# Eight-core two-layer block: last dense units by halves of the tokens, first products by halves, x in two transfers, first casts on ScalarE, fillers between transposes

## The chip, the cores and the metric

The kernel runs as one program on the 8 cores (two dies of four) of one Trainium2 chip. The cores don't exchange data. The metric is device time in microseconds of the slowest core.

## The reference, cut to what matters

x is 2 x 1024 tokens of width 128. Six residual steps follow each other, each behind a layer norm without weights:

```
x = x + 0.5 * L0_ffn(ln(x))     # 8 experts, top 2 by sigmoid gates, exact gelu, 128 -> 512 -> 128
x = x + L0_attn(ln(x))          # causal, 16 heads of 8
x = x + 0.5 * L0_ffn(ln(x))     # the same weights again
x = x + 0.5 * L1_ffn(ln(x))     # softmax over 8 experts; experts 1 to 7 share perturbed weights
x = x + L1_attn(ln(x))          # causal, 16 heads of 64, each core has 4 heads
x = x + 0.5 * L1_ffn(ln(x))     # each core ends with a quarter of its sequence
```

where for a dense step, per expert e,

```
h = gelu(u @ W1[e] + b1[e]);  out += gate[:, e] * (h @ W2[e] + b2[e])
```

The perturbed weights of L1 need the 5% smallest and largest magnitudes, which a binary search finds beside the first three steps.

## The kernel before, in words

Four cores take one sequence of 1024 tokens (8 tiles of 128), and all four repeat the same dense work on it. Instructions are written out by hand for each engine in its own order, with semaphores between the engines; there is no scheduler. The steps are called moe 0, attention 0 (`a0`), moe 1, mix 0 (`m0`), attention 1 (`a1`) and mix 1 here.

Every step begins with the same chain over two halves ("chunks", c0 and c1) of 512 tokens:

- VectorE (`norm_vector`): statistics of each tile (L309; L302 where `norm_early` takes the first half ahead), aggregates (L312), nine small steps on 128x8 numbers (L315 to L327), then eight tiles u (L329), each of which raises `norm_u`.
- TensorE (`transpose_tensor`): `keep_warm` issues some products of 512 columns that nobody reads (L335), then eight transposes of u (L344), each of which waits for its tile.
- ScalarE (`split_scalar`) copies each transposed half from PSUM as uT (float32, only before moe) and as uH (float16); VectorE (`split_vector`, L363) writes the rest uL. A product is then three float16 products, L286, L287 and L288 (`three`).
- In a moe step TensorE computes the gates out of uT (L646, 8 columns each) ahead of the first product, and waits there for seven small loads (`load.gate`).

A dense step is a loop over units (expert, quarter of the 512 hidden features): 32 in a moe step, 8 in a mix step. `hidden(n)` is six matmuls of 512 columns into two PSUM banks, ScalarE applies gelu (L510), `outputs(n)` is eight float32 products (L474, two instructions each) into a bank for each half; hidden runs two units ahead of outputs. After an expert's last unit VectorE adds the two halves, weighted, to x (`combine`, L541). The last expert's combines stand ahead of the next norm, with the first half's statistics between them.

GpSimd splits the experts' first weights wf into `slot_hi` (a cast, L422) and `slot_lo` (L424). Ahead of attention 1 it writes constants (L1747, L1750, L1752). SyncE issues all loads from one queue, x first, then the first two experts, the seven gate loads, and others.

Of the kernel before, what the change touches and what calls it, by code (L numbers as in the profile page):

```python
# [22 lines left out]
ACT = mybir.ActivationFunctionType  # L23
AX_X = mybir.AxisListType.X

P = 128
# [81 lines left out]
def build(nc, a):  # L108
    with ExitStack() as ctx:
# [88 lines left out]
        load = sems("load", "x gate mix brow l0 a1 own rows")  # L198
# [139 lines left out]
        def transpose_tensor(pe, n, src, warm=0):  # L338
# [3 lines left out]
            for t in range(n.tk.tiles):  # L342
# [3 lines left out]
                if t % per == per - 1:  # L346
                    i.then_inc(n.tr, 1)

# [66 lines left out]
        def split_gpsimd(pool, f):  # L415

            for e in range(E0):
# [4 lines left out]
                nc.gpsimd.tensor_copy(slot_hi(e), wf[:, e % 2, :]).then_inc(split.hi, 1)  # L422
# [3 lines left out]
        def ffn_gpsimd(pool):  # L426

            perturb_gpsimd(pool, 0, len(PERTURB))

# [10 lines left out]
        def ffn_tensor(pe, f, ne, tk, weights, bias, search=None, gate=(), ready=None):  # L440

            def hidden(n):
# [11 lines left out]
                for c in range(tk.chunks):  # L454
                    m = three(pe, hidden_bank(n, tk)[:, c, :], (hH[:, w], hL[:, w]),
                              (uH[:, tk.columns(c)], uL[:, tk.columns(c)]), True, True)
                m.then_inc(f.h1, 1)

            def outputs(n):
# [6 lines left out]
                for c in range(tk.chunks):  # L466
# [15 lines left out]
            for n in range(units):  # L482
# [9 lines left out]
                outputs(n)  # L492
# [33 lines left out]
        def ffn_vector(dve, f, ne, tk, xs, bias, search=None, gate=(None, None), last_step=None, few=False):  # L526
# [5 lines left out]
            def combine(e, c):  # L532

                dve.wait_ge(f.y, tk.chunks * (FC * e + FC - 1) + c + 1)
# [1209 lines left out]
        def attn1_gpsimd(pool, n):  # L1744

            for h in range(PAIR):
                nc.gpsimd.memset(sq1[DH1 * h:DH1 * (h + 1), 1 - h, :], 0.0).then_inc(n.spare, 1)  # L1747
                pool.wait_ge(n.spare, h + 1)
            for v_ in range(2):
# [212 lines left out]
        def _(sp):  # L1962
            sp.dma_start(x[:, :, :], a["x"].rearrange("(t p) d -> p t d", p=P)).then_inc(load.x, 16)
# [40 lines left out]
        def _(pool):  # L2004
# [15 lines left out]
            nc.gpsimd.memset(v0[:, :, :, DH0:DH0 + 1], 1.0).then_inc(const.vone, 1)  # L2020
            split_gpsimd(pool, moe[0].f)
# [12 lines left out]
        def _(pe):  # L2034
# [4 lines left out]
            for k in (0, 1):  # L2039
                m = moe[k]  # L2040
                transpose_tensor(pe, m.n, u, (16, 22)[k])
                moe_gate_tensor(pe, m.n, m.g)
                pe.wait_ge(m.n.lo, m.n.c0 + m.n.tk.chunks)
                ffn_tensor(pe, m.f, E0, EVERY, moe_weights, bias_tensor(pe, m.f, m.g, E0, EVERY, b2_0), search_tensor(pe, k),
                           ready=lambda e: (loaded(k, e), (split.lo, e + 1 if k == 0 else E0)))
                if k == 0:
                    transpose_tensor(pe, norm["a0"], u, 22)
# [3 lines left out]
            for k in (0, 1):  # L2051
                m = mix[k]
                transpose_tensor(pe, m.n, u, (26, 10)[k])
                pe.wait_ge(m.n.lo, m.n.c0 + m.n.tk.chunks)
                pe.wait_ge(ptb.lo, 1)
                ffn_tensor(pe, m.f, E1, m.n.tk, mix_weights, bias_tensor(pe, m.f, m.g, E1, m.n.tk, b2_1),
                           gate=mix_gate_tensor(pe, m.n2, m.g))
                if k == 0:
                    transpose_tensor(pe, norm["a1"], u, 26)
# [134 lines left out]
```

## Time and profile before

| | |
|---|---|
| median of 3 runs | 577.55 us (576.47 to 577.55) |
| the profiled execution | 576.99 us, span 575.3 us on its slowest core (core 3) |
| spans of the 8 cores | 566.6 to 575.3 us |
| mean granted TensorE clock of the cores | 0.922 to 0.939 |
| TensorE busy | 506.0 us (88%) |
| VectorE busy | 350.8 us (61%) |
| ScalarE busy | 298.9 us (52%) |
| GpSimd busy | 126.5 us (22%) |

The span runs from a core's first instruction to its last; the profiled execution's own time lies 1.7 us above it. Times in the rows further down are microseconds from the span's start. A granted clock of 1.00 is 2.4 GHz and one of 0.50 is 1.2 GHz.

### The profile page before, as it was taken

What the parts mean: (1) busy time and instruction counts of PE and PEld (TensorE: products, weight loads), DVE (VectorE), ACT (ScalarE), POOL (GpSimd) and SP (SyncE); (2) the same over time, 40 slices, a digit from 0 to 9 for tenths busy, and PEclk for the clock granted to TensorE, in tenths of its full rate; (3) what the DMA queues carried; (4) which work ended last, traced back from release to release, by engine and by line L of the source; (5) the groups of instructions that cost most, each with busy time, mean ns of one, the idle gap of its engine ahead of it and who ended that gap; (6) DMA issues with size and microseconds to landing.
All of it is one profiled execution on the core that took longest, in us unless ns stands there. A gap on an engine that the chain in (4) does not pass through costs nothing.

```text
span 575.3 us, 10288 instructions; the slowest of 8 cores (566.6 to 575.3 us)
## 1 busy us (share of the span) xinstructions
PE 506.0 (88%) x4056; PEld 323.6 (56%) x4056; DVE 350.8 (61%) x978; ACT 298.9 (52%) x437; POOL 126.5 (22%) x177
## 2 busy tenths in 40 slices
PE   5999999988777887888979999999989976869886
PEld 2687878774322232333346877787648732546755
DVE  5745565566787787863075567552462467688553
ACT  0556556631457566657616656563146032747825
POOL 5211152000002222212100000008731133447300
PEclk8699999998998799988898999999979877879998
DMA  8822221111000000000000111100040004022000
GB/s 163 249 80 74 75 93 38 38 36 38 0 2 1 1 1 3 1 2 1 1 0 2 38 38 38 36 2 10 10 92 2 1 5 105 2 55 58 3 1 9
DMA packets 12226, 20.21 MB, mean 35 GB/s; under 512 B 3209, under 2 KB 5906, under 8 KB 12050
## 3 DMA queue, kind: packets, MB, share of 16 engines
q1 hardware_dynamic: 12178, 19.55, 12.5%
q8 instruction: 32, 0.52, 0.4%
q14 instruction: 16, 0.13, 0.1%
HBM read 12.04 MB, written 4.33 MB: 28 GB/s over the span
## 4 chain that ended last, share of the span: by engine, by line
PE 71%; DVE 15%; ACT 9%; issue 3%; DMA 1%; ACTq 0%; DVEq 0%
PE psum L474 23%; PE psum L286 8%; PE psum L287 8%; PE psum L288 7%; PE psum L890 6%; ACT arena L998 4%; PE psum L845 3%; DVE mx L1820 2%; PE psum L870 2%; DVE mx L1063 2%; DVE u L329 1%; DVE x L541 1%; PE psum L344 1%; PE psum L601 1%; PE psum L876 1%
## 5 line engine op out<-in xcount | busy, mean ns | idle before, releaser
L474 PE MATMUL psum<-ws,arena 128*128 128x128 f32 x1024 | 128.3, 280 | 0.4 <-DVE x L541 0.2
L474 PEld LDWEIGHTS psum<-ws,arena 128*128 128x128 f32 x1024 | 123.4, 194 | 6.9 <-issue 1.8
L510 ACT ACTIVATE arena<-psum,b 128x1024 f32<-128x1024 f32 (+1 forms) x80 | 83.4, 1046 | 67.3 <-PE psum L288 67.1
L1063 DVE TENSOR_REDUCE mx<-psum 128x8 f32<-128x1024 f32 x72 | 85.5, 1221 | 21.8 <-PE psum L870 16.5
L998 ACT ACTIVATE arena<-psum 128x1024 f32<-128x1024 f32 x72 | 71.4, 1025 | 34.5 <-PE psum L845 34.2
L541 DVE SCALAR_TENSOR_TENSOR x<-psum,gw,x 128x128 f32<-128x128 f32 x144 | 39.1, 343 | 39.9 <-PE psum L474 39.5
L1040 POOL TENSOR_SCALAR_AFFINE_SELECT arena<-arena 128x256 f32<-128x256 f32 x64 | 26.0, 406 | 168.9 <-ACT arena L998 168.9
L287 PE MATMUL psum<-uH,ws 128*128 128x512 f16 x128 | 50.8, 397 | 0.0
L286 PE MATMUL psum<-uH,ws 128*128 128x512 f16 x128 | 50.7, 396 | 0.0
L288 PE MATMUL psum<-uL,ws 128*128 128x512 f16 x128 | 50.5, 395 | 0.0
L890 PE MATMUL psum<-arena 128*32 128x384 f32 (+3 forms) x480 | 42.3, 464 | 0.0
L870 PE MATMUL psum<-arena 32*128 32x128 f16 (+2 forms) x336 | 28.2, 268 | 13.4 <-ACT arena L998 11.1
L1199 DVE TENSOR_TENSOR below<-psum,rank 128x4 f32<-128x4 f32 x31 | 5.0, 162 | 54.3 <-PE psum L1265 53.4
L335 PE MATMUL psum<-identb 128*128 128x512 bf16 x134 | 32.4, 398 | 3.0 <-POOL maskt L2014 3.0
L845 PE MATMUL psum<-arena 32*128 32x512 f16 (+3 forms) x192 | 29.6, 352 | 5.3 <-ACT arena L998 2.6
L1726 ACT ACTIVATE arena<-psum 128x512 f32<-128x512 f32 x36 | 21.7, 602 | 21.9 <-PE psum L1545 21.7
L356 ACT ACTIVATE uH<-psum 128x512 f16<-128x512 f32 (+1 forms) x11 | 6.4, 578 | 50.3 <-PE psum L344 50.3
L1186 ACT ACTIVATE miss<-key_in,edge 128x512 f16<-128x512 uint16 x32 | 22.7, 712 | 15.7 <-DVE edge L1221 15.7
L1186 ACT ACTIVATE miss<-m2a,edge 128x512 f16<-128x512 uint16 x32 | 22.7, 712 | 13.2 <-DVE edge L1221 13.2
L845 PEld LDWEIGHTS psum<-arena 32*128 32x128 f16 x192 | 7.3, 93 | 37.4 <-issue 18.2
L870 PEld LDWEIGHTS psum<-arena 32*128 32x128 f16 x336 | 11.8, 96 | 27.4 <-ACT arena L998 16.8
L1820 DVE TENSOR_REDUCE mx<-psum 128x1 f32<-128x512 f32 (+3 forms) x48 | 23.8, 550 | 4.8 <-PE psum L1517 4.8
(301 smaller groups left out, 945.0 us busy)
## 6 DMA issues: line engine op xcount, KB each, us to landing
kept<-ws SPq DMA_DIRECT2D x8, 512.0 KB, 4.5
ws<-kept SPq DMA_DIRECT2D x8, 512.0 KB, 3.2
arena<-arena SPq DMA_DIRECT2D x24, 128.0 KB, 2.3
arena<-in_W SPq DMA_DIRECT2D x8, 256.0 KB, 5.7
ws<-in_W SPq DMA_DIRECT2D x8, 256.0 KB, 5.3
arena<-in_PJ SPq DMA_DIRECT2D x2, 512.0 KB, 6.0
x<-in_x SPq DMA_DIRECT2D x1, 512.0 KB, 3.9
arena<-mrow SPq DMA_DIRECT2D x20, 2.0 KB
```

The source lines that it names most:

```text
L286: pe.matmul(out, lH, rH, start=start, stop=False, skip_group_check=skip)
L287: pe.matmul(out, lL, rH, start=False, stop=False, skip_group_check=skip)
L288: return pe.matmul(out, lH, rL, start=False, stop=stop, skip_group_check=skip)
L474: m = nc.tensor.matmul(b[:, t * D:(t + 1) * D], fh[:, n % HB, r], wo[:, w], start=q == 0 and t == 0, stop=q == FC - 1 and t == tk.per_chun ...
L510: nc.scalar.activation(dst, pre, func, bias=bias).then_inc(f.act, 1)
L541: m = nc.vector.scalar_tensor_tensor(out=xs[:, tt, :], in0=out_bank(e, c, tk)[:, t * D:(t + 1) * D], scalar=gw[:, e, tt:tt + 1], in1=xs[:, ...
L845: m = nc.tensor.matmul(o_[:, at:at + w_], k0[r, g, kt * P:(kt + 1) * P], q0[r, g, q:q + w_], start=True, stop=True)
L870: m = nc.tensor.matmul(o_[:, j * CH + c_:j * CH + c_ + nb * P], q0[r, g, t * P:(t + 1) * P], k0[r, g, k0_ * P:(k0_ + nb) * P], start=first ...
L890: m = nc.tensor.matmul(bank[6 + qc][32 * j:32 * j + 32, q:q + w_], v0[:, kt, HG * g + j, :], probs_of(g, j // 2, h)[:, j % 2, c:c + w_], s ...
L998: nc.scalar.activation(probs_of(g, hp, h).rearrange("p j n -> p (j n)"), slot0("s", v), ACT.Exp, scale=float(DH0) ** -0.5).then_inc(n.exp, 1)
L1063: nc.vector.reduce_max(mx0[:, b % 2, :, at:at + 3 * step + 1:step], o_.rearrange("p (j s n) -> p j s n", j=2, n=P), AX_X).then_inc(n.mxd, 1)
L1186: nc.scalar.activation(miss[:, j, :].bitcast(F16), keys(r, j), ACT.Sign, scale=-1.0, bias=edge[:, part:part + 1], accum_out=cnt[:, j:j + 1 ...
```

## The change

Nothing is computed differently; orders, waits and some transfers are.

1. `ffn_tensor`: the outputs of the last two units of a dense step with two halves come half by half (both units' first half, then both units' second half), and the combine of the last expert waits for them accordingly.
2. `hidden(0)` waits for uL of each half just ahead of that half, where both were waited for ahead of the call.
3. x is loaded in two transfers, and the first norm takes the first half's statistics as soon as that is there.
4. The casts of the first two experts' weights stand on ScalarE, ahead of its first copies out of PSUM. GpSimd begins its part of the split only when the first norm's eighth tile is written.
5. Between two transposes of a call TensorE issues a product of 256 columns into bank 3 that nobody reads (7 in each call but the last), and the first call has 22 products in `keep_warm` instead of 16.
6. GpSimd's constants of attention 1, but for the first two, wait for that norm's eighth tile.

```diff
-        load = sems("load", "x gate mix brow l0 a1 own rows")
+        load = sems("load", "x x2 gate mix brow l0 a1 own rows")
...
-        def transpose_tensor(pe, n, src, warm=0):
+        def transpose_tensor(pe, n, src, warm=0, between=False):
...
+                if between and t < n.tk.tiles - 1:
+                    nc.tensor.matmul(bank[3][:, 0:2 * P], identb[:, :],
+                                     identb[:, :].unsqueeze(1).to_broadcast([P, 2, P]), start=True, stop=True)
...
-                nc.gpsimd.tensor_copy(slot_hi(e), wf[:, e % 2, :]).then_inc(split.hi, 1)
+                if e >= 2:
+                    nc.gpsimd.tensor_copy(slot_hi(e), wf[:, e % 2, :]).then_inc(split.hi, 1)
...
+        def first_halves_scalar(act):
+
+            for e in range(2):
+                act.wait_ge(wraw[e], 16)
+                nc.scalar.activation(slot_hi(e)[:, 0:DFF], wf[:, e, 0:DFF], ACT.Copy).then_inc(split.hi, 1)
...
                 for c in range(tk.chunks):
+                    if n == 0:
+                        pe.wait_ge(n_.lo, n_.c0 + c + 1)
                     m = three(pe, hidden_bank(n, tk)[:, c, :], (hH[:, w], hL[:, w]),
...
-                outputs(n)
+                if tk.chunks == 1 or n < units - 2:
+                    outputs(n)
+            if tk.chunks > 1:
+                for c in range(tk.chunks):
+                    for n in (units - 2, units - 1):
+                        outputs(n, (c,))
...
-                dve.wait_ge(f.y, tk.chunks * (FC * e + FC - 1) + c + 1)
+                if e == ne - 1 and tk.chunks == NCH:
+                    dve.wait_ge(f.y, NCH * (FC * ne - 2) + 2 * (c + 1))
+                else:
+                    dve.wait_ge(f.y, tk.chunks * (FC * e + FC - 1) + c + 1)
...
+            pool.wait_ge(norm["a1"].u, norm["a1"].u0 + T)
             for v_ in range(2):
                 nc.gpsimd.memset(v1[:, v_, :, :, DH1:DH1 + 1], 1.0).then_inc(n.ones, 1)
...
-            sp.dma_start(x[:, :, :], a["x"].rearrange("(t p) d -> p t d", p=P)).then_inc(load.x, 16)
+            rows = a["x"].rearrange("(t p) d -> p t d", p=P)
+            sp.dma_start(x[:, 0:TPC, :], rows[:, 0:TPC, :]).then_inc(load.x, 16)
+            sp.dma_start(x[:, TPC:, :], rows[:, TPC:, :]).then_inc(load.x2, 16)
...
+            pool.wait_ge(moe[0].n.u, moe[0].n.u0 + T)
             split_gpsimd(pool, moe[0].f)
...
-                transpose_tensor(pe, m.n, u, (16, 22)[k])
+                transpose_tensor(pe, m.n, u, (22, 22)[k], True)
                 moe_gate_tensor(pe, m.n, m.g)
-                pe.wait_ge(m.n.lo, m.n.c0 + m.n.tk.chunks)
...
-                    transpose_tensor(pe, norm["a0"], u, 22)
+                    transpose_tensor(pe, norm["a0"], u, 22, True)
...
-                transpose_tensor(pe, m.n, u, (26, 10)[k])
-                pe.wait_ge(m.n.lo, m.n.c0 + m.n.tk.chunks)
+                transpose_tensor(pe, m.n, u, (26, 10)[k], k == 0)
...
-                    transpose_tensor(pe, norm["a1"], u, 26)
+                    transpose_tensor(pe, norm["a1"], u, 26, True)
...
+                if k == 0:
+                    first_halves_scalar(act)
                 split_scalar(act, m.n, True)
...
-                norm_vector(dve, m.n, x, u, (load.x, 16) if k == 0 else done[2])
+                if k == 0:
+                    norm_early(dve, m.n, x, (load.x, 16))
+                    norm_vector(dve, m.n, x, u, (load.x2, 16), TPC)
+                else:
+                    norm_vector(dve, m.n, x, u, done[2])
```

On TensorE, the program's start before (psum, identb, u, uT, uH and uL as above, ws the expert weights, cT the gates' weights; brackets name the semaphores that an instruction waits for):

```order
L335 MATMUL psum<-identb 128x512 x15
L344 MATMUL psum<-ident,u 128x128 [waits norm_u] x8
L646 MATMUL psum<-cT,uT 128x8 [waits norm_full,load_gate]
...
L646 MATMUL psum<-cT,uT 128x8 [waits norm_full]
...
L286 MATMUL psum<-uH,ws 128x512 [waits split_lo,wload0,norm_lo]
```

and the same place now:

```order
L335 MATMUL psum<-identb 128x512 x21
L344 MATMUL psum<-ident,u 128x128 [waits norm_u]
L349 MATMUL psum<-identb 128x256
L344 MATMUL psum<-ident,u 128x128 [waits norm_u]
...
L668 MATMUL psum<-cT,uT 128x8 [waits norm_full,load_gate]
...
L286 MATMUL psum<-uH,ws 128x512 [waits norm_lo,split_lo,wload0]
L287 MATMUL psum<-uH,ws 128x512
L288 MATMUL psum<-uL,ws 128x512
L286 MATMUL psum<-uH,ws 128x512 [waits norm_lo]
```

Six more leading products and a filler behind each of seven transposes stand there, and the second half of `hidden(0)` has its own wait.

On ScalarE, the start before:

```order
L355 ACT_TABLE_LOAD [waits norm_tr]
L355 ACTIVATE uT<-psum 128x512 [waits const_ident]
L356 ACTIVATE uH<-psum 128x512
L355 ACTIVATE uT<-psum 128x512 [waits norm_tr]
...
L653 ACTIVATE ga<-psum 128x64 [waits g0_z]
```

and now (arena holds wf):

```order
L438 ACT_TABLE_LOAD [waits wraw0]
L438 ACTIVATE ws<-arena 128x512 [waits const_ident]
L438 ACTIVATE ws<-arena 128x512 [waits wraw1]
L358 ACTIVATE uT<-psum 128x512 [waits norm_tr]
L359 ACTIVATE uH<-psum 128x512
```

The table load and two casts moved ahead of the first copy, and both wait for loads of weights.

On GpSimd, the constants of attention 1 before:

```order
L1747 MEMSET arena 64x1024 [waits f2_x]
L1747 MEMSET arena 64x1024 [waits t1_spare]
L1750 MEMSET arena 128x16 [waits t1_spare]
L1752 MEMSET arena 1x2048 [waits t1_ones]
```

and now:

```order
L1769 MEMSET arena 64x1024 [waits f2_x]
L1769 MEMSET arena 64x1024 [waits t1_spare]
L1773 MEMSET arena 128x16 [waits norm_u,t1_spare]
L1775 MEMSET arena 1x2048 [waits t1_ones]
```

The third and all behind it wait for the norm's tiles.

## Rows read from the trace of the kernel before

**Rows 1.** The page, the chain that ended last, its shares by engine.

```profile
PE 71%; DVE 15%; ACT 9%; issue 3%; DMA 1%; ACTq 0%; DVEq 0%
```

**Rows 2.** Timeline of the start: start, duration, engine, line, operation, count, idle before.

```profile
3.00 5.76 PE L335 MATMUL psum<-identb 128*128 128x512 bf16 x16 [3.00 <-POOL maskt L2014]
...
15.10 3.55 PE L646 MATMUL psum<-cT,uT 128*128 128x8 f32 x16 [1.09 <-ACT uT L355]
18.50 0.59 PE L286 MATMUL psum<-uH,ws 128*128 128x512 f16 x1
...
4.78 1.64 DVE L309 BATCH_NORM_STATS2 bn<-x 128x6 f32<-128x128 f32 x8 [2.83 <-DMA x<-in_x]
...
7.66 1.00 DVE L320 SCALAR_TENSOR_TENSOR nrm<-nrm 128x8 f32<-128x8 f32 x1
...
9.91 3.57 DVE L329 TENSOR_SCALAR u<-x,mv,nrm 128x128 f32<-128x128 f32 x8
...
13.06 1.28 ACT L355 ACT_TABLE_LOAD   x1 [13.06 <-PE psum L344]
...
7.48 1.16 POOL L424 TENSOR_TENSOR ws<-arena,ws 128x512 f16<-128x512 f32 x1
10.01 0.61 POOL L422 CAST ws<-arena 128x512 f16<-128x512 f32 x1 [1.37 <-DMA arena<-in_W]
```

**Rows 3.** Timeline of the start, SyncE's queue: the last gate load.

```profile
6.16 0.43 SPq L1969 DMA_DIRECT2D br<-in_br  x1
```

**Rows 4.** DMA issues of 2.8 to 6.7 us: KB each, us to landing.

```profile
ws<-in_W SPq DMA_DIRECT2D x1, 256.0 KB, 8.1
```

**Rows 5.** Windows on TensorE: length, busy (count), granted clock, DMA share, GB/s.

```profile
18.50:24.40 5.90, 5.90 (x15) 0.50 0.95 344
...
140.50:143.90 3.40, 2.73 (x7) 0.50 0.02 5
...
300.90:307.70 6.80, 6.80 (x22) 0.50 0.01 2
...
420.40:427.20 6.80, 5.86 (x14) 0.50 0.82 175
...
464.80:471.60 6.80, 5.16 (x15) 0.50 0.00 0
```

**Rows 6.** Timeline of the end of moe 0 and the norm of attention 0.

```profile
115.77 1.95 PE L474 MATMUL psum<-ws,arena 128*128 128x128 f32 x16
...
130.73 1.13 DVE L541 SCALAR_TENSOR_TENSOR x<-psum,gw,x 128x128 f32<-128x128 f32 x4 [4.11 <-PE psum L474]
...
131.37 4.91 PE L335 MATMUL psum<-identb 128*128 128x512 bf16 x22
...
132.69 1.11 DVE L541 SCALAR_TENSOR_TENSOR x<-psum,gw,x 128x128 f32<-128x128 f32 x4
...
137.23 2.14 DVE L329 TENSOR_SCALAR u<-x,mv,nrm 128x128 f32<-128x128 f32 x8
```

**Rows 7.** Timeline of the start of moe 1.

```profile
300.08 2.72 PE L646 MATMUL psum<-cT,uT 128*128 128x8 f32 x16
...
303.08 1.28 ACT L501 ACT_TABLE_LOAD   x1
...
305.48 1.11 ACT L510 ACTIVATE arena<-psum,b 128x1024 f32<-128x1024 f32 x1 [0.90 <-PE psum L288]
```

**Rows 8.** Timeline of the start of mix 0.

```profile
419.46 0.68 DVE L363 TENSOR_TENSOR uL<-psum,uH 128x512 f16<-128x512 f32 x1
...
421.34 0.61 PE L286 MATMUL psum<-uH,m1H 128*128 128x512 f16 x1 [1.42 <-DVE uL L363]
```

**Rows 9.** Timeline of the start of attention 1.

```profile
462.28 3.51 DVE L329 TENSOR_SCALAR u<-x,mv,nrm 128x128 f32<-128x128 f32 x8
...
463.05 1.83 POOL L1752 MEMSET arena<- 1x2048 f16 x1
...
470.62 1.11 ACT L1682 ACTIVATE arena<-psum,bqs 64x1024 f16<-64x1024 f32 x1 [3.56 <-PE psum L288]
```

More of the change, by code:

```diff
@@ L438, in build, with ffn_tensor @@
         AHEAD_UNITS = 2
-        def ffn_tensor(pe, f, ne, tk, weights, bias, search=None, gate=(), ready=None):
+        def ffn_tensor(pe, f, ne, n_, weights, bias, search=None, gate=(), ready=None):
+            tk = n_.tk
             def hidden(n):
@@ L457, in hidden, with outputs @@
                 m.then_inc(f.h1, 1)
-            def outputs(n):
+            def outputs(n, chunks=range(tk.chunks)):
                 e, q = divmod(n, FC)
@@ L465, in outputs @@
                 w = slice(q * D, (q + 1) * D)
-                for c in range(tk.chunks):
+                for c in chunks:
                     if c == 0:
@@ L2040, in _ @@
                 m = moe[k]
-                transpose_tensor(pe, m.n, u, (16, 22)[k])
+                transpose_tensor(pe, m.n, u, (22, 22)[k], True)
                 moe_gate_tensor(pe, m.n, m.g)
-                pe.wait_ge(m.n.lo, m.n.c0 + m.n.tk.chunks)
-                ffn_tensor(pe, m.f, E0, EVERY, moe_weights, bias_tensor(pe, m.f, m.g, E0, EVERY, b2_0), search_tensor(pe, k),
+                ffn_tensor(pe, m.f, E0, m.n, moe_weights, bias_tensor(pe, m.f, m.g, E0, EVERY, b2_0), search_tensor(pe, k),
                            ready=lambda e: (loaded(k, e), (split.lo, e + 1 if k == 0 else E0)))
                 if k == 0:
-                    transpose_tensor(pe, norm["a0"], u, 22)
+                    transpose_tensor(pe, norm["a0"], u, 22, True)
                     pe.wait_ge(norm["a0"].lo, norm["a0"].c0 + NCH)
@@ L2052, in _ @@
                 m = mix[k]
-                transpose_tensor(pe, m.n, u, (26, 10)[k])
-                pe.wait_ge(m.n.lo, m.n.c0 + m.n.tk.chunks)
+                transpose_tensor(pe, m.n, u, (26, 10)[k], k == 0)
                 pe.wait_ge(ptb.lo, 1)
-                ffn_tensor(pe, m.f, E1, m.n.tk, mix_weights, bias_tensor(pe, m.f, m.g, E1, m.n.tk, b2_1),
+                ffn_tensor(pe, m.f, E1, m.n, mix_weights, bias_tensor(pe, m.f, m.g, E1, m.n.tk, b2_1),
                            gate=mix_gate_tensor(pe, m.n2, m.g))
                 if k == 0:
-                    transpose_tensor(pe, norm["a1"], u, 26)
+                    transpose_tensor(pe, norm["a1"], u, 26, True)
                     pe.wait_ge(norm["a1"].lo, norm["a1"].c0 + NCH)
```

## The prediction

> **What bounds the kernel now.** I read the chain of work that ended last first. TensorE carries most of it and VectorE most of what is left [rows 1]: in the dense steps products follow one another without a gap, so there nothing is to be had. The time that an edit of order can move lies between the steps, where the chain runs from TensorE's last output through VectorE's combines and norm to the transposes, ScalarE's copies, and back. I therefore read the timelines of these places engine by engine, and then TensorE's granted clock around them.
>
> The start is the longest such place. VectorE begins the statistics when x is there, at 4.78, writes the first tile at 9.91, and needs 3.57 for the eight tiles. One step of 128x8 numbers took 1.00 and ended when GpSimd's subtraction of 7.48 ended, and GpSimd's next cast falls among the tiles [rows 2]. The same eight tiles took 2.14 with GpSimd idle [rows 6]. ScalarE then loads a table, 1.28, that stands behind its wait for the transposes. The gates take 3.55, and the first product starts at 18.50 [rows 2]. It starts at a granted clock of 0.50, which lasts until 24.4 [rows 5].
>
> The clock is the second thing to see. In the four later norms that the change touches, TensorE has leading products, then a gap, transposes at the pace of the tiles, and a gap until uL is ready. In each of these the clock fell, and the first products behind it ran at 0.50: 140.5 to 143.9, 300.9 to 307.7, 420.4 to 427.2, 464.8 to 471.6 [rows 5].
>
> The third is the order at a step's end: the first combine starts at 130.73, the second half's only at 132.69, and its half was ready before that, since leading products already run from 131.37 [rows 6]. VectorE, which does combine, statistics, combine, statistics, sets the time here.
>
> **The change part by part.** All sums are on core 3, the slowest.
>
> *Start.* x in two transfers: the first half's statistics, 4 x 0.205 = 0.82, go ahead of the second half's landing, which I put at 0.2 later than now (bounds 0 and 0.47, about one issue of the queue, whose rows are 0.43 long [rows 3]). With GpSimd held back, the slow step loses 0.83. So the first tile comes at 9.91 - 0.82 - 0.83 + 0.2 = 8.5, the last at 10.6. TensorE is later than that: 16 leading products end at 8.76 [rows 2], six more of 0.22 (4.91 / 22, [rows 6]) end at 10.1. Transposes and fillers, 0.11 for half of such a product's columns, then follow until about 11.9. ScalarE has the table behind it, but must wait for the second expert's weights, which land at 10.0 [rows 2], and cast them, about 0.6; it is free at 10.7, and the first half's uT is there at about 11.6, where it was there at 15.1. Its cost there is nearly nothing because the transposes end no sooner. If that load came later, each microsecond would go straight onto the start.
>
> What ends last now is another wait: the gates also need seven small loads. The last is issued at 6.16 [rows 3], and now 0.5 later. A transfer of weights in the same queue, issued ahead of all seven, took 8.1 [rows 4]. It was issued before 3.4 and landed at about 11, so they land behind 11.0; at the same 8.1 the last one lands at 14.8. I take 12.5, since they are small and stand right behind it. With the gates at 2.72, as in moe 1 [rows 7], the first product starts at 15.3 instead of 18.50: **-3.2** (bounds -0.2, with 14.8 and the slow gates of 3.55, and -4.2). GpSimd's held subtraction is ready at 10.6 + 1.2 = 11.8 and costs nothing.
>
> The slow stretch behind it was 5.9, worth 2.95 at full clock [rows 5]. The six extra products and seven fillers keep TensorE at work until 11.9; then come a gap and gates of 8 columns. In moe 1 the clock fell during just such gates [rows 5, 7]. I take half: **-1.5** (bounds 0 and -2.95).
>
> *Ends of moe 0, moe 1 and mix 0.* The first half's last outputs are complete one half unit sooner, 8 of the 16 instructions of a unit, which take 1.95 [rows 6], so 0.9. The second half's come when they did. VectorE's first combine and statistics then fit ahead of the second combine, and the norm starts 0.9 sooner, three times: **-2.7** (bounds -1.5 if part of it is taken by the second half's outputs, and -3.3). TensorE's leading products of 4.9 still end ahead of the first tile, so they don't eat it: 131.37 + 4.91 = 136.3 against 137.23 + 0.3 - 0.9 = 136.6.
>
> *Fillers in four later norms.* Where the tiles come every 2.14 / 8 = 0.27 [rows 6], a transpose of about 0.13 and a filler of 0.11 fit into that, so they delay nothing. If all tiles were ready they would cost 7 x 0.11 = 0.75 a call, at half clock twice that. What they may bring is the clock. Attention 0: 2.73 busy at 0.50, so at most 1.4; I take **-1.0**. Moe 1: first products from 302.8 to 307.7, at most 2.5, but gelu's table, behind the gates' exponential, is loaded only at 303.08 + 1.28 and the first gelu can't end before 305.7, so at most 2.0; with the gates in the way **-1.0**. Mix 0: 421.34 to 427.2 [rows 5, 8], at most 2.9; **-2.3**. Attention 1: the first copy out of PSUM waits for six products, at 0.43 against 0.22, so at most 1.3 of the stretch gets through [rows 5, 9]; **-1.2**. The lower bound of each is nothing.
>
> Here a rule speaks against the change. The Trainium skill, "TensorE: Matmul & The Clock Gate", Part 4 on the transpose, says that a transpose doesn't count as work that keeps the full clock. By that rule only the fillers' 0.75 of some 2.15 would count, and the falls would stay. By this rule, the trace agrees so far: in attention 0 nothing but transposes and gaps stands between the end of the leading products at 136.3 [rows 6] and the fall at 140.5 [rows 5]. With fillers between them no row here shows it.
>
> *First product by halves.* In mix 0 the first half's uL is there at 420.14 [rows 8], the product starts at 421.34. Its first three matmuls, 0.65 at full clock, move ahead of the second wait: **-0.65** (bounds 0 and -1.2). In the moe steps the gates end behind both halves of uL: nothing.
>
> *Attention 1.* The eight tiles took 3.51 against 2.14, beside GpSimd's constants [rows 6, 9]. With these behind the tiles: **-1.4** (bounds 0 and -1.6). The constants then end at about 467, and need to be there only for ScalarE's and TensorE's work behind 470.62 [rows 9]: nothing.
>
> *Sum.* -3.2 - 1.5 - 2.7 - 1.0 - 1.0 - 2.3 - 1.2 - 0.65 - 1.4 = -15.0. Against the profiled execution's 576.99 that is 562.0; the median of the runs lies 0.56 above it, so **562.6**.
>
> **The rivals.**
>
> *The clock falls all the same.* Speaking for it: the gaps around the transposes stay, 1.4 ahead of the first product [rows 8]. Against: 0.11 of each 0.27 between tiles turns from idle to busy, and the gap ahead of the transposes closes. Then the terms -1.5, -1.0, -1.0, -2.3 and -1.2 go and the start keeps 2.4 of its 3.2: 7.2 gained, 569.8 to 570.3; I say 570.
>
> *The gate loads land late.* At 14.8, the start brings 0.9 instead of 3.2, and TensorE stands idle from 11.9 for 3 and starts at half clock: 3.8 less, 566.4. For it: the transfers' engines are still busy to 0.95 at 18.5 to 24.4 [rows 5]; against: the loads are small.
>
> *Everything stays hot and the start goes by its lower bound*: -4.2 - 2.95 - 2.7 - 1.4 - 2.0 - 2.9 - 1.3 - 0.65 - 1.4 = -19.5, so 558.
>
> *Slower.* ScalarE stands in front of the second expert's weights. It landed at 10.0 [rows 2] and is needed by 10.7; each microsecond behind that is a microsecond of the whole. The point from which it decides is a landing at 10.7 + 15 = 26, or at 18 when the clock falls too. At 27 it would give 579. Against it: one more issue is 0.43 long, and the bytes ahead are the same.
>
> *The change does nothing.* This would need VectorE's norm not to be what is waited for; the timeline names it at each place, so I give it almost nothing.
>
> **How the numbers follow.** Forecast, 559.5 to 566: 0.60. Clock falls all the same, 567 to 572: 0.20. Late gate loads: 0.08. All hot, under 559.5: 0.07. Slower: 0.03. Nothing: 0.02. A measurement of this kernel tells 0.2%, 1.2 us, from no change. Faster is 0.95, same 0.02, slower 0.03. The range of 8 in 10 leaves out part of the hot case and the slow ones and takes in the fallen clock up to 570: 558.5 to 570.
>
> **What would show it.** In the profile after: the first product at about 15.3, with TensorE's gate waiting for a load and not for uT; the four stretches at 0.50 gone or halved; eight tiles in 2.2 at the start and in attention 1; the second combine right behind the first half's statistics. I am wrong if the clock still reads 0.50 behind the transposes, if ScalarE's cast of the second expert ends behind 11, or if cold stretches appear inside attention 0 and 1 that are not there now: the cores' spans differ by 8.7 already with the same program, and the slowest of eight counts.

## The result and the profile after

The changed kernel took 562.12 us in the median of 4 runs, against 577.55 for the one before on the same chip. The ratio is 0.9722 with a 95% interval of 0.9689 to 0.9755: faster by 2.8%. The runs were 560.13, 561.38, 562.85 and one of 626.06, in which one die ran at a lower clock: here and below the medians take in such runs, the ratios don't, and two experiments have no ratio because of them. Without it, and with a further run of 561.99 that the ratio takes in, the median is 561.68. The profiled execution took 560.13, its slowest core is now core 5 with a span of 558.4, and the mean granted clock, which was 0.922 to 0.939 on the cores, is now 0.938 to 0.955.

On the page, the chain that ended last now reads as follows, where VectorE had 15% [rows 1]:

```profile
PE 74%; DVE 10%; ACT 10%; issue 3%; DMA 2%; SPq 1%; ACTq 0%; DVEq 0%
```

TensorE's share grew because the time between the steps shrank, and most of that was VectorE's. A timeline of the start on core 5 (start, duration, engine, line, operation, count, idle before) shows it:

```profile
3.00 7.16 PE L335 MATMUL psum<-identb 128*128 128x512 bf16 x22 [3.00 <-POOL maskt L2039]
...
3.69 0.87 DVE L302 BATCH_NORM_STATS2 bn<-x 128x6 f32<-128x128 f32 x4 [1.74 <-DMA x<-in_x]
...
5.93 0.87 DVE L309 BATCH_NORM_STATS2 bn<-x 128x6 f32<-128x128 f32 x4 [1.37 <-DMA x<-in_x]
...
7.92 0.17 DVE L320 SCALAR_TENSOR_TENSOR nrm<-nrm 128x8 f32<-128x8 f32 x1
...
9.14 1.19 ACT L438 ACTIVATE ws<-arena 128x512 f16<-128x512 f32 x2
9.32 2.14 DVE L329 TENSOR_SCALAR u<-x,mv,nrm 128x128 f32<-128x128 f32 x8
...
10.96 0.60 ACT L358 ACTIVATE uT<-psum 128x512 f32<-128x512 f32 x1 [0.62 <-PE psum L344]
...
11.55 2.27 POOL L428 TENSOR_TENSOR ws<-arena,ws 128x512 f16<-128x512 f32 x2 [5.44 <-DVE u L329]
...
12.01 1.95 PE L668 MATMUL psum<-cT,uT 128*128 128x8 f32 x16 [0.17 <-DMA br<-in_br]
...
13.82 0.38 PE L286 MATMUL psum<-uH,ws 128*128 128x512 f16 x1
```

The step that took 1.00 takes 0.17, the eight tiles 2.14 for 3.57, ScalarE copies uT right behind the transposes, and the gates need 1.95 for 3.55, as the clock is at 1.00 [rows 2]. What they wait for last is a load, by 0.17 here and by 0.6 at most on any core.

Windows on core 5 over the places of [rows 5] (length, busy PE, PEld, DVE, ACT and POOL with counts, granted clock, DMA share, GB/s), and one inside attention 0:

```profile
17.20:24.40 7.20, 7.20 (x51) 5.52 (x50) 5.94 (x31) 2.78 (x3) 1.45 (x2) 1.00 0.97 332
132.90:136.30 3.40, 3.40 (x27) 1.99 (x28) 0.53 (x1) 1.75 (x3) 0.00 (x0) 1.00 0.00 0
...
171.00:198.30 27.30, 24.42 (x169) 7.02 (x167) 18.26 (x17) 14.38 (x15) 5.28 (x13) 0.51 0.01 2
...
298.00:304.80 6.80, 6.57 (x40) 3.92 (x40) 6.21 (x31) 6.12 (x10) 0.00 (x0) 1.00 0.00 1
412.00:418.80 6.80, 6.65 (x38) 3.78 (x39) 6.21 (x34) 5.01 (x6) 0.61 (x1) 1.00 0.74 156
451.90:458.70 6.80, 5.20 (x42) 2.97 (x43) 3.97 (x7) 4.65 (x5) 2.34 (x3) 1.00 0.23 54
```

The stretches at 0.50 behind the norms are gone, on all cores but core 3, which still has one of 3.4 at the start. But inside attention 0 there is one of 27.3 us at 0.51, with TensorE busy for 24.42 of it. Five cores have it at this length and three at 13.7; before, two cores had it at 13.7 and six at 24 or 27.3.

The ends of the steps, here of moe 0 and of moe 1 (from its norm's tiles on), answer to [rows 6] and [rows 8]:

```profile
121.55 1.13 DVE L563 SCALAR_TENSOR_TENSOR x<-psum,gw,x 128x128 f32<-128x128 f32 x4 [2.12 <-PE psum L488]
...
124.18 4.91 PE L335 MATMUL psum<-identb 128*128 128x512 bf16 x22
124.38 1.13 DVE L563 SCALAR_TENSOR_TENSOR x<-psum,gw,x 128x128 f32<-128x128 f32 x4 [0.80 <-PE psum L488]
...
128.95 2.15 DVE L329 TENSOR_SCALAR u<-x,mv,nrm 128x128 f32<-128x128 f32 x8
...
408.77 2.39 DVE L329 TENSOR_SCALAR u<-x,mv,nrm 128x128 f32<-128x128 f32 x8
...
412.02 0.38 PE L286 MATMUL psum<-uH,m1H 128*128 128x512 f16 x1 [0.47 <-DVE uL L366]
...
412.96 0.39 PE L286 MATMUL psum<-uH,m1H 128*128 128x512 f16 x1
```

From TensorE's last output (where the leading products begin) to the first tile it was 137.23 - 131.37 = 5.86, and is 128.95 - 124.18 = 4.77: 1.09 less. The second half's combine now waits for its outputs by 0.80, so VectorE no longer sets this time. In mix 0 (the last three rows) the first half's product starts 0.94 ahead of the second's. And in attention 1 (answering to [rows 9]) the constants have moved behind the tiles:

```profile
447.98 2.15 DVE L329 TENSOR_SCALAR u<-x,mv,nrm 128x128 f32<-128x128 f32 x8
...
450.25 0.17 POOL L1773 MEMSET arena<- 128x16 f16 x1 [3.94 <-DVE u L329]
...
450.48 1.80 POOL L1775 MEMSET arena<- 1x2048 f16 x1
```

A single core's times depend on where its cold stretches fall, so I cut each core's trace at the first tile of each norm and at the first product behind it, and took means over the 8 cores. The fourth line is the prediction's terms put into these stages:

```
               start  moe 0  attention 0  moe 1  mix 0  a1 norm  attention 1  rest  mean span  slowest
before         19.2   116.8     162.4     117.5  44.2    5.4       90.2      16.7     572.6     575.3
after          13.6   114.6     161.7     115.0  40.3    3.95      89.0      16.8     555.0     558.4
difference     -5.6    -2.3      -0.8      -2.4  -3.9   -1.5       -1.2      +0.1     -17.6     -16.9
predicted      -3.2    -2.4      -1.0      -1.9  -3.85  -1.4       -1.2       0       -15.0
```

(start: to the first product; moe 0: from there to the next norm's first tile; attention 0, moe 1 and mix 0: from a norm's first tile to the next norm's; a1 norm: from its first tile to its first product; attention 1: from there to mix 1's first tile.)

The differences are of unrounded means. Each mean is of one profiled execution, and attention 0 is the stage that scatters: between versions that don't differ in it, its mean differs by 1 to 2 us. Attention 1 has differed by 1.2, the others by less than 1.

### The profile page after: what moved, and what is told of

It reads as the page before. It is cut to its first block, busy times and chain, and to the rows that moved or that the text cites. A ratio compares the mean times of both kernels' runs of the same rounds, so it can differ in the third digit from the quotient of the medians.

```text
span 558.4 us, 10374 instructions; the slowest of 8 cores (550.8 to 558.4 us)
## 1 busy us (share of the span) xinstructions
PE 500.1 (90%) x4097; PEld 319.9 (57%) x4097; DVE 345.2 (62%) x978; ACT 299.7 (54%) x439; POOL 124.9 (22%) x175
## 4 chain that ended last, share of the span: by engine, by line
PE 74%; DVE 10%; ACT 10%; issue 3%; DMA 2%; SPq 1%; ACTq 0%; DVEq 0%
PE psum L488 24%; PE psum L286 7%; PE psum L287 7%; PE psum L288 7%; PE psum L912 7%; ACT arena L1020 4%; PE psum L335 3%; PE psum L867 3%; DVE mx L1843 2%; PE psum L892 2%; DVE mx L1085 2%; PE psum L898 1%; PE psum L623 1%; ACT arena L990 1%; PE psum L1564 1%
## 5 line engine op out<-in xcount | busy, mean ns | idle before, releaser
L286 PE MATMUL psum<-uH,ws 128*128 128x512 f16 x128 | 48.5, 379 | 0.5 <-ACT arena L529 0.5
L288 PE MATMUL psum<-uL,ws 128*128 128x512 f16 x128 | 48.5, 379 | 0.0
L287 PE MATMUL psum<-uH,ws 128*128 128x512 f16 x128 | 48.5, 379 | 0.0
L912 PE MATMUL psum<-arena 128*32 128x384 f32 (+3 forms) x480 | 44.1, 481 | 0.0
L892 PE MATMUL psum<-arena 32*128 32x128 f16 (+2 forms) x336 | 30.6, 288 | 12.4 <-ACT arena L1020 9.9
L335 PE MATMUL psum<-identb 128*128 128x512 bf16 x140 | 34.9, 407 | 3.0 <-POOL maskt L2039 3.0
L867 PE MATMUL psum<-arena 32*128 32x512 f16 (+3 forms) x192 | 31.2, 368 | 5.1 <-ACT arena L1020 2.6
```

Source lines behind the costliest of these rows:

```text
L286: pe.matmul(out, lH, rH, start=start, stop=False, skip_group_check=skip)
L287: pe.matmul(out, lL, rH, start=False, stop=False, skip_group_check=skip)
L288: return pe.matmul(out, lH, rL, start=False, stop=stop, skip_group_check=skip)
L335: nc.tensor.matmul(bank[1], identb[:, :], identb[:, :].unsqueeze(1).to_broadcast([P, TPC, P]), start=True, stop=True)
L867: m = nc.tensor.matmul(o_[:, at:at + w_], k0[r, g, kt * P:(kt + 1) * P], q0[r, g, q:q + w_], start=True, stop=True)
L892: m = nc.tensor.matmul(o_[:, j * CH + c_:j * CH + c_ + nb * P], q0[r, g, t * P:(t + 1) * P], k0[r, g, k0_ * P:(k0_ + nb) * P], start=first ...
```

## The experiments

Each is the changed kernel with one edit, unless it says otherwise; times are medians, ratios are to the kernel before on the same chip. Since intervals of half a per cent hide effects of 1 us, the stages are read too, as means over the 8 cores of the profiled execution, as above. "Mean span" is that of the same execution.

### No fillers between the transposes

```diff
-                if between and t < n.tk.tiles - 1:
+                if False and between and t < n.tk.tiles - 1:
```

> The changed kernel without the filler matmuls between the transposes; everything else (halves, two loads of x, casts, held GpSimd work) stays. The theory that the fillers keep TensorE's clock up behind the norms expects stretches at granted 0.50 again right behind the norms of mixture-of-experts 1, of mixer 0 and of the attentions, each followed by matmuls at twice the spacing, and a time 5 to 8 us above the changed kernel's 562.1, so about 568. The rival theory, that it is the closer work ahead of the norms (last outputs by halves, so a shorter pause) that keeps the clock up, expects no such stretches and a time within 1 us of the changed kernel's. The start should fall to 0.50 as well by the first theory and cost 1.5 of these us.

565.61 us, ratio 0.9777 (0.9726 to 0.9827). The time is only 3.5 above the changed kernel's, where 5 to 8 were expected, and the two intervals overlap. The mean span is 561.8, 6.8 above the changed kernel's; over all runs that are in the ratios it is 560.9 for 555.2. So the fillers earn their keep. Core 5, at the start, attention 0, moe 1 and mix 0:

```profile
14.00:20.80 6.80, 6.80 (x19) 2.58 (x20) 5.70 (x28) 3.94 (x5) 0.54 (x1) 0.56 1.04 329
136.30:139.70 3.40, 3.40 (x10) 1.19 (x9) 0.00 (x0) 1.05 (x2) 0.00 (x0) 0.54 0.00 0
300.30:303.70 3.40, 3.40 (x11) 1.23 (x10) 3.23 (x18) 2.38 (x4) 0.00 (x0) 0.56 0.02 5
412.00:418.80 6.80, 6.19 (x26) 2.54 (x25) 6.30 (x29) 4.09 (x6) 1.73 (x3) 1.00 0.20 60
```

The stretches are back at the start, in attention 0 and in moe 1, but not in mix 0, whose stage takes 40.3 as before the edit; in attention 1 a stretch of 3.4 stands behind the norm on six cores. By stage the fillers are worth 0.5 + 1.2 at the start and in moe 0, 2.8 in attention 0, 1.6 in moe 1, nothing in mix 0 and 0.9 in attention 1. The 2.8 is the least certain of these: from first product on the stage takes 160.5 here and 157.7 in the changed kernel, but 159.8 in the next experiment, where the clock behind the norm is 1.00 as well. So the first theory holds for four places. In mix 0 the rest of the change is enough, of which closer work ahead of the norm, the rival, is a part.

### Transposes as fillers

```diff
-                    nc.tensor.matmul(bank[3][:, 0:2 * P], identb[:, :],
-                                     identb[:, :].unsqueeze(1).to_broadcast([P, 2, P]), start=True, stop=True)
+                    nc.tensor.transpose(bank[3][:, 0:P], ident[:, :], ident[:, :])
```

> The changed kernel with each filler matmul of 256 columns replaced by one more float32 transpose of a constant into the same unused bank: TensorE is busy in the same gaps, but with transposes. Theory A, that transposes don't hold the clock and only matmuls do, expects the 0.50 stretches behind the norms as in the kernel without fillers, 5 to 8 us slower than the changed kernel. Theory B, that any busy TensorE work holds the clock, expects granted clocks behind the norms as in the changed kernel and the same time within 1 us.

560.56 us, ratio 0.9689 (0.9646 to 0.9733): no slower than with matmuls. Windows of core 6, the slowest, at the same four places:

```profile
13.80:20.60 6.80, 6.57 (x39) 3.88 (x40) 5.96 (x29) 4.83 (x6) 1.10 (x2) 1.00 1.00 332
131.50:134.90 3.40, 3.40 (x29) 1.99 (x29) 0.63 (x1) 1.65 (x3) 0.00 (x0) 1.00 0.00 0
298.60:305.40 6.80, 6.57 (x43) 4.28 (x43) 6.07 (x28) 6.11 (x12) 0.00 (x0) 1.00 0.01 4
411.00:417.80 6.80, 6.07 (x33) 2.91 (x32) 6.27 (x30) 4.41 (x6) 1.08 (x3) 1.00 0.40 83
```

With nothing but float32 transposes between the leading products and the gap ahead of the first product, the clock is 1.00 at all four. The norms' stages agree within 0.1 with those of the changed kernel on the mean. (One core of eight had 0.50 at the start, as in the changed kernel; attention 0 was 2.1 longer on the mean, from longer stretches at 0.50 inside it.) Theory B holds: what counts is that TensorE is busy, not with what. The rule weighed in the prediction, in the Trainium skill, "TensorE: Matmul & The Clock Gate", Part 4, that a transpose doesn't count as busy in the way a product does, isn't what the trace shows here.

### The kernel before, with the fillers alone

```diff
+                if between and t < n.tk.tiles - 1:
+                    nc.tensor.matmul(bank[3][:, 0:2 * P], identb[:, :],
+                                     identb[:, :].unsqueeze(1).to_broadcast([P, 2, P]), start=True, stop=True)
```

> The kernel before with one part of the change alone, the filler matmuls between transposes at the places where the changed kernel has them. If the fillers by themselves hold the clock, the 0.50 stretches behind the norms of moe 1, mixer 0 and attention 1 go, and the time falls by the clock's terms of the prediction, 1.5 + 1.0 + 1.0 + 2.3 + 1.2 = 7.0 us at most, to about 571 of 577.6. If the shorter pause ahead of the norm is needed too, the stretches stay, some of the fillers run at half clock and lengthen the transposes by up to 7 x 0.2 us at each norm, and the time is 577 to 580.

574.55 us, ratio 0.9930 (0.9906 to 0.9954). Core 3, the slowest, at the start and behind the norms of attention 0, moe 1, mix 0 and attention 1:

```profile
20.00:25.40 5.40, 5.40 (x18) 2.69 (x18) 3.50 (x16) 2.82 (x4) 1.77 (x2) 0.51 0.93 326
141.00:147.80 6.80, 5.01 (x42) 2.90 (x42) 2.77 (x3) 3.98 (x5) 0.00 (x0) 1.00 0.00 0
301.30:308.10 6.80, 6.06 (x42) 3.89 (x40) 5.75 (x22) 3.72 (x7) 0.00 (x0) 1.00 0.01 2
421.00:427.80 6.80, 5.44 (x31) 3.19 (x32) 6.08 (x33) 5.41 (x6) 0.87 (x2) 1.00 0.67 157
466.00:472.80 6.80, 5.99 (x40) 2.99 (x39) 3.92 (x6) 4.88 (x5) 0.00 (x0) 0.78 0.16 38
```

The fillers alone hold the clock in three norms; at the start, where the tiles are late, and in part in attention 1, where they come slowly beside GpSimd's constants, they don't. At the start the stretch lasts 13.7 us on three cores and comes in pieces of 3.4 on the other five. Mix 0 takes 41.0 instead of 44.2: either part of the change is enough there. The mean span fell by 4.4, of the 7.0 that the prediction's clock terms came to: 3.2 in mix 0, 1.2 in moe 1, 1.0 in attention 1 and 0.6 up to the end of moe 0, less 1.1 more in attention 0 and 0.7 more in attention 1's norm. So the first theory holds for the later norms and the second, closer work ahead, for the start.

### Last outputs not by halves

```diff
-                if tk.chunks == 1 or n < units - 2:
-                    outputs(n)
+                outputs(n)
```

and the combine's wait as before.

> The changed kernel with the last two outputs of each 1024-token-wide dense stage in the old order (one unit after the other, both halves of the tokens), so that the combine of the first half waits for nearly the whole last unit again. The prediction's term says 0.9 us at each of three ends, 2.7 us in all, so about 564.8 against 562.1. The rival, that the halves only moved the wait to the second half's statistics, expects less than 0.5 us in all. A third: the longer pause before the norms lets the clock fall in spite of the fillers, then 4 us or more.

562.84 us, ratio 0.9727 (0.9686 to 0.9767); mean span 557.2, 2.3 more. Core 0, the end of moe 0:

```profile
123.18 1.12 DVE L555 SCALAR_TENSOR_TENSOR x<-psum,gw,x 128x128 f32<-128x128 f32 x4 [4.11 <-PE psum L488]
123.81 4.91 PE L335 MATMUL psum<-identb 128*128 128x512 bf16 x22
...
129.66 2.14 DVE L329 TENSOR_SCALAR u<-x,mv,nrm 128x128 f32<-128x128 f32 x8
```

129.66 - 123.81 = 5.85, as before the change and 1.08 more than 4.77. The stages say 0.8 in moe 0, 1.15 in moe 1 and 1.1 in mix 0, 3.0 for the predicted 2.7. Attention 1 happened to be 1.2 shorter and attention 0 0.7 longer, which is most of how 3.0 becomes 2.3 in the span; the median is 0.7 above the changed kernel's; the time alone couldn't have told this theory from its rival.

### GpSimd not held at the start

```diff
-            pool.wait_ge(moe[0].n.u, moe[0].n.u0 + T)
```

> The changed kernel, with GpSimd no longer held until the first norm is scaled; the casts of the first two experts stay on ScalarE. GpSimd's first subtraction then starts behind ScalarE's cast, near 10.4, beside VectorE's scaling of u (9.3 to 11.5). If GpSimd slows VectorE beside it, the eight scalings take 2.6 to 3.5 us instead of 2.14, and the first product comes 0.5 to 1.3 us later. The rival: the gates wait for their load at 12.0 anyway, so the first product stays at 13.6 on the mean of the cores and the time within 0.5 us. I hold the rival likelier for the first 0.5 us and expect 0 to 0.8 us in all.

564.06 and 565.22 us in the two runs that the ratio of 0.9775 (0.9716 to 0.9834) rests on, 570.08 in the median of all 5. Core 0, the slowest of the profiled execution:

```profile
9.51 3.84 DVE L329 TENSOR_SCALAR u<-x,mv,nrm 128x128 f32<-128x128 f32 x8
10.12 2.38 POOL L428 TENSOR_TENSOR ws<-arena,ws 128x512 f16<-128x512 f32 x2 [4.00 <-ACT ws L438]
...
13.56 2.27 PE L668 MATMUL psum<-cT,uT 128*128 128x8 f32 x16
```

The tiles take 3.84 for 2.14 (3.75 to 4.04 on seven cores, 2.14 on the eighth), and the first product comes at 15.25 on the mean instead of 13.64: 1.6 later, more than I had allowed, and the rival fell. The mean span is 1.7 longer. The gate loads hide less than I thought, because in the changed kernel they hold the gates up by only 0.17.

### The casts back on GpSimd as well

```diff
-                if e >= 2:
-                    nc.gpsimd.tensor_copy(slot_hi(e), wf[:, e % 2, :]).then_inc(split.hi, 1)
+                if True:
+                    nc.gpsimd.tensor_copy(slot_hi(e), wf[:, e % 2, :]).then_inc(split.hi, 1)
...
-                if k == 0:
-                    first_halves_scalar(act)
```

and GpSimd not held.

> The changed kernel with the casts of the first two experts back on GpSimd, GpSimd not held, and ScalarE's tables loaded where its first instruction stands; x in two loads, fillers and halves stay. If the start's gain comes from GpSimd's absence beside the norm, u is scaled 1 to 2.5 us later than 9.3, its scalings take 3 to 3.5 us, and the first product comes 2.5 to 4 us later than the changed kernel's 13.6 on the mean. If it comes from x in two loads and closed gaps alone, the first product stays within 1 us of 13.6. In time: +2 to +4 by the first, up to +1 by the second.

567.44 us, ratio 0.9835 (0.9778 to 0.9893). Core 7:

```profile
5.91 0.87 DVE L309 BATCH_NORM_STATS2 bn<-x 128x6 f32<-128x128 f32 x4 [0.68 <-DMA x<-in_x]
7.65 0.61 POOL L426 CAST ws<-arena 128x512 f16<-128x512 f32 x1 [1.55 <-DMA arena<-in_W]
...
10.25 1.16 POOL L428 TENSOR_TENSOR ws<-arena,ws 128x512 f16<-128x512 f32 x1
11.86 2.14 DVE L329 TENSOR_SCALAR u<-x,mv,nrm 128x128 f32<-128x128 f32 x8
...
15.49 3.55 PE L668 MATMUL psum<-cT,uT 128*128 128x8 f32 x16 [0.74 <-ACT uT L358]
```

x was as early as in the changed kernel, yet the first tile comes at 11.86, when GpSimd's last subtraction has ended at 11.41. The first product is at 17.5 on the mean, 3.8 later, and moe 0 behind it takes 2.0 more, with a stretch at 0.50 of 3.4 to 10.2 us at or across its start on every core. That is the first theory, and it is most of the start's gain; how much of the 3.8 is GpSimd's and how much that of ScalarE's table, which moved with the casts, this run doesn't part. The Trainium skill, "SBUF — State Buffer", "Who interferes with whom", says that VectorE and GpSimd share a pair of ports, and that a VectorE instruction that takes both of its port pairs, or reads two operands from SBUF while GpSimd reads, has to take turns with GpSimd. The trace agrees with that: a small step of 0.17 takes 1.00 and ends with GpSimd's subtraction [rows 2], and tiles of 2.14 take 3.84 above.

### x in one load

```diff
-            sp.dma_start(x[:, 0:TPC, :], rows[:, 0:TPC, :]).then_inc(load.x, 16)
-            sp.dma_start(x[:, TPC:, :], rows[:, TPC:, :]).then_inc(load.x2, 16)
+            sp.dma_start(x[:, :, :], rows).then_inc(load.x, 16)
```

> The changed kernel with x in one load again, its statistics taken in one go behind it; casts, held GpSimd and fillers stay. The statistics of the eight tiles take about 2.5 us behind the landing instead of half of them lying ahead of it, so u should come 0.5 to 1.3 us later than 9.3. By the prediction's term the first product moves by as much. The rival: the gates wait for their loads near 12.0, with 22 warm-up matmuls before, so half of it or all is hidden and the time stays within 0.5 us. I hold +0.3 us likeliest.

561.19 us, ratio 0.9707 (0.9660 to 0.9754), so the time is unchanged. The first tile is 1.3 later on the mean (10.27 for 8.96), the first product 0.9 (14.54 for 13.64), and moe 0 behind it 0.65 shorter. The time follows the rival, the stage the prediction's term: of the 0.9 only a quarter of a microsecond is left by the next norm, and the mean span is 554.5 for 555.0.

### Both low parts awaited in mix 0, constants not held in attention 1

```diff
-                    if n == 0:
-                        pe.wait_ge(n_.lo, n_.c0 + c + 1)
+                    if n == 0 and c == 0:
+                        pe.wait_ge(n_.lo, n_.c0 + tk.chunks)
...
-            pool.wait_ge(norm["a1"].u, norm["a1"].u0 + T)
```

> Two parts undone that lie in different stages, so that each is read by itself: mixer 0's first products wait for the low parts of both halves of the tokens again, and GpSimd's constants of attention 1 are no longer held behind that attention's norm. Mixer 0: the time from u to the first product was 4.55 us before and is 3.2 in the changed kernel. If the first product by halves gives all 1.37 of it, it is back at 4.5; the prediction gave it 0.65, then 3.8 to 3.9, the rest being the fillers' clock. Attention 1: 5.44 before, 3.95 now; back at 5.3 to 5.5 if GpSimd beside the norm is the whole cause, at 4.5 if the cold clock had a part. In time +1.5 to +2.9.

These runs have no ratio, so only the two norms are read, on the cores (0, 1, 6 and 7) whose dense steps take the usual time. Core 0:

```profile
406.55 0.69 DVE L366 TENSOR_TENSOR uL<-psum,uH 128x512 f16<-128x512 f32 x1
...
408.41 0.38 PE L286 MATMUL psum<-uH,m1H 128*128 128x512 f16 x1 [1.50 <-DVE uL L366]
...
445.58 3.52 DVE L329 TENSOR_SCALAR u<-x,mv,nrm 128x128 f32<-128x128 f32 x8
```

Mix 0's first product comes 4.3 behind the tile instead of 3.2 (on all 8 cores), so the halves give 1.1 of the 1.4 between before and after (4.6 and 3.2). But VectorE's next work comes later in turn, and the whole of mix 0, on the cores with the commonest length, is 0.7 longer (41.5 for 40.8): as a term of the sum, the predicted 0.65 was right. In attention 1 it is 5.35 instead of 3.95, the tiles 3.52 for 2.15, and before the change it was 5.44: GpSimd beside the norm is nearly the whole cause.

### Fillers inside attention 0

Attention 0 was left to explain: its stretch at 0.50 decides which core is slowest.

```diff
                 o_ = slot0("s", v)
+                if v < 14:
+                    nc.tensor.matmul(o_[:, 0:CH], identb[:, :], identb[:, :].unsqueeze(1).to_broadcast([P, TPC, P]),
+                                     start=True, stop=True)
```

> The changed kernel with one more matmul of 512 columns ahead of each of attention 0's first 14 score groups, where TensorE is busy for 4.7 of 7 us in the stretch before the granted clock falls to 0.50 for 27 us on most cores. Theory A: that fall comes from TensorE's gaps there; filled, the fall goes or halves to 13.7 us, and attention 0 takes 152 to 155 us on the mean of the cores instead of 157.7, time 3 to 5 us below 562. Theory B: TensorE isn't what limits there and the fall has another cause, or the fillers lie on its path: attention 0 takes 157.7 + 14 x 0.2 = 160.5 us or stays, and the time is 562 to 565.

558.97 us, ratio 0.9689 (0.9636 to 0.9742). The long stretch is gone on seven cores and 17 us long on core 1, which had 163.6 from first product to next norm and so set the span of 561.1; the mean is 155.0 for 157.7, and lies below that of every version without these fillers (157.1 to 160.5). So theory A, with one core left out.

### The same, with early fillers and the gate loads first

```diff
+                if 2 <= k < MAX_AHEAD and not diagonal:
+                    nc.tensor.matmul(o_[:, 0:CH], identb[:, :], identb[:, :].unsqueeze(1).to_broadcast([P, TPC, P]),
+                                     start=True, stop=True)
...
+            sp.dma_start(slot_out(1), a["W"][1][:, DFF:]).then_inc(wload[1], 16)
```

(the load moved from `load_expert` to behind the gates' loads).

> As the kernel before it in this list (fillers in the first 14 score groups of attention 0), with two more edits: the same filler ahead of the early row-maximum products, for the cold stretches of 3.4 us that some cores show at 144 and 154, and, at the start, the load of the second expert's output weights queued behind the gates' loads. The start: the gates wait 0.17 us for their last load in the changed kernel, landing at 12.0; the load should now land near 11, the first product on the mean at 13.3 to 13.5 instead of 13.64, no more, as TensorE's own work bounds it. Attention 0: 1 us less than with the score fillers alone if the early stretches go, 0.5 to 1.5 us more if the early fillers lie on the path.

561.27 us, ratio 0.9705 (0.9663 to 0.9747), mean span 551.6. The first product stays at 13.6: with the load moved, TensorE's own work bounds the start, and the loads' 0.17 was worth nothing. Attention 0 is 0.5 shorter than with the score fillers alone.

### Fillers at the end of attention 0 too

```diff
-                if v < 14:
+                if v < 14 or v >= ITEMS - 14:
```

> Score fillers of attention 0 at its first 14 groups and also at its last 14, for the cold stretches of 3.4 to 6.8 us near 265 and 287 on half of the cores. If the gaps of TensorE cause those as well, attention 0 takes 1 to 2 us less than with the first 14 alone; if the last groups follow one another through TensorE, up to 14 x 0.2 = 2.8 us more.

563.26 us in the median of runs from 554.56 to 563.68, without a ratio, which settles nothing. The stretches near 265 went on all cores, those near 280 on all but three, but two cores have one of 13.7 near 174, and attention 0 takes 155.3, no less than with the first 14 alone. What the fillers cost and what the clock gives back can't be told apart here.

### Two fillers where the gaps are widest

```diff
-                if v < 14:
+                for i in range(2 if 4 <= v < 12 else v < 16):
```

on the version with the early fillers and the gate loads first.

> The version with fillers in attention 0 (ahead of its score groups and its early row-maximum products) and the gates' loads ahead of the second expert's output weights, with two fillers instead of one ahead of score groups 4 to 11 and one up to group 15. With one filler a cold stretch of 3.4 us stood at 172 to 175 on most cores, followed on three by one of 17 us. If the gaps there are still the cause, both go, attention 0 takes 152 to 153.5 us on the mean of the cores (154.5 with one filler) and at most 155 on any, and the time is 554 to 557. If two fillers are more than the gaps hold, they lie on the path: 8 x 0.2 = 1.6 us more, attention 0 at 155 to 156, and the time 558 to 560.

555.42 us in the median of 5 (554.64 to 555.99), ratio 0.9622 (0.9606 to 0.9639). This interval lies apart from the changed kernel's, so the version beats both. Core 5, its slowest, in the stretch ahead and the one that was cold; then the changed kernel's core 5 in the same stretches:

```profile
164.00:171.00 7.00, 6.39 (x43) 2.05 (x39) 4.08 (x5) 5.93 (x7) 1.76 (x5) 1.00 0.02 4
171.00:198.30 27.30, 22.73 (x250) 8.00 (x248) 22.02 (x22) 17.58 (x18) 6.64 (x17) 1.00 0.01 2
```

```profile
164.00:171.00 7.00, 4.71 (x32) 1.41 (x30) 4.31 (x6) 5.49 (x7) 1.22 (x3) 1.00 0.00 1
```

TensorE goes into it with 6.39 of 7 us busy instead of 4.71, and the clock stays up: 250 matmuls in the 27.3 us, 12 of them fillers, instead of 169. No core has a stretch longer than 6.8 in attention 0 any more. Its mean, 155.3, and its longest, 157.4, missed the 152 to 153.5 and the 155 that I expected, since stretches of 3.4 to 6.8 near 208, 239 and 262 remain, and on half of the cores one of 3.4 near 175. The mean falls into the 155 to 156 of the other theory, that two fillers are more than the gaps hold; it was 154.5 with one filler, so some of the eight more may lie on the path. What improved is the slowest core, 157.4 for 161.9 there and 554.3 for 558.4 in the span. The mean span is no lower than with one filler (551.9 and 551.6); the slowest core is. All five runs lie under the one-filler version's 557.88 to 561.45, so the narrower spread isn't one profile's luck, but which of the doubled fillers brings it stays open.

## Why the prediction came out right, and where it missed

The time, 562.6 predicted and 562.12 measured, is closer than its steps were, and that closeness is partly luck. The mean of the cores' spans fell by 17.6, where the terms added up to 15.0. But the slowest core counts: it lay 2.7 above the mean before, in the profiled execution, and 3.4 to 6.6 above it in the four runs of the changed kernel that the ratio takes in. What the start brought too much, the spread of the cores took away.

**The start** was mis-sized: -5.6 on the mean and 13.8 on core 5, against -3.2 and 15.3, and so outside its own bound of -4.2. A part of this is the core: the sum was made on core 3, which began its products at 18.50, and the mean core at 19.24. I had the gates at 12.5 and 2.72 long, after the row of moe 1, where the clock was falling; they began at 11.8 on the mean, and the first product came 1.8 behind, at full clock. Nor did the second half of x come 0.2 later: the second half's statistics began at 5.56 on the mean, where with one load all of them began at 5.85 (6.10 in the experiment). The mechanism was right: undone one at a time, GpSimd beside the norm and the table are 3.8 of it, x in two loads 0.9, fillers 0.5.

**The clock** was held at every norm (but for 3.4 us at the start on core 3), and the sizes of its terms fit by stage. But the cause that I gave was too narrow in mix 0, where the rest of the change does it without fillers, and the rival of a fall in spite of the fillers (570) had rested in part on a rule on transposes that the experiment with transposes as fillers refutes.

**Ends by halves**: -0.9 each predicted, 0.8 to 1.15 measured by undoing them. **Mix 0 in all**: -3.85 and -3.9. **Attention 1's constants**: -1.4 and -1.5.

**Attention 0** is the step that failed for the slowest core. I had expected 1.0 less; the mean is 0.8 less, which is within its scatter, but the slowest core went from 156.5 (core 3 before, from first product on) to 160.9 (core 5 after), 4.4 more. Before, that core had 27 us at 0.50 in it in all, and after, core 5 had 44; the longest stretch went from 13.7 to 27.3. Over all ten versions without fillers in its score groups (80 cores), the stage's time grows by a third of a microsecond with each microsecond at 0.50 in it, with a correlation of 0.97. I had named such stretches as what would make me wrong. That they decide the spread of the cores shows in the last experiment: with them shortened the slowest core lay 1.5 to 2.6 above the mean, and the time was 555.42.

## What to carry to other kernels

Look at the granted clock behind each gap of TensorE: idle time off the critical chain can still halve the pace of the products behind it, and products or transposes that nobody reads, put into the gaps, buy it back, as long as they fit. Keep GpSimd's work away from VectorE's short steps on the critical chain. When an edit shifts the whole program, a stage that wasn't touched can turn cold on some core; compare stages over all cores before crediting or blaming the edit.

## What the runs showed of the hardware that was not expected

- Float32 transposes as fillers held TensorE's clock at 1.00 in the same windows as bfloat16 products did.
- x in two transfers was complete no later than in one: the second half's statistics began at 4.8 to 6.0 on the 8 cores, those of the whole, before, at 4.7 to 7.3. The means over the cores are 5.6 to 6.1 in the eleven profiles with two transfers, and 5.85, 6.10 and 6.26 in the three with one; that two are sooner isn't shown.
- The same program spends 154.1 to 161.9 us in attention 0 on different cores, without any exchange between them, according to how long it is at 0.50 there in all: 20.5 us on the core of 154.1, 44.4 on that of 161.9.
